# A graph network's third-layer pass: TensorE's step of the maximum chain moves behind the new pair's sums

**Profiler page.** How to read it: one execution, slowest core, us unless ns; L and a number is a source line. 1 busy time by engine, 2 the same in 40 slices (tenths; PEclk the granted TensorE clock), 3 DMA queues, 4 the chain that set the end, 5 groups by cost and what they waited for, 6 DMA issues and landing times. The chain is left out here.

```text
span 3789.7 us, 53960 instructions
## 1 busy us (share of the span) xinstructions
PE 2109.9 (56%) x13884; PEld 1740.4 (46%) x13884; DVE 2606.1 (69%) x6924; ACT 944.5 (25%) x2445; POOL 2196.2 (58%) x2151
## 2 busy tenths in 40 slices
PE   5720566650004610944366565655656688888886
PEld 5520566540003510534356563655655456666654
DVE  2883888999476964487756555554545678888886
ACT  2100001000000000110346542000000367777774
POOL 0877577778316745017477772777773355555562
PEclk7555555775556865565687867777677899999997
DMA  3000233210102201026244442533331588888881
GB/s 129 7 7 22 91 98 98 67 46 3 52 20 51 67 16 61 7 63 196 67 106 106 106 105 73 162 105 105 105 105 57 163 270 246 249 244 247 243 239 36
DMA packets 298159, 401.70 MB, mean 106 GB/s; under 512 B 121253, under 2 KB 218125, under 8 KB 296461
## 3 DMA queue, kind: packets, MB, share of 16 engines
q1 hardware_dynamic: 208152, 219.12, 18.5%
q0 software_dynamic: 87456, 170.60, 17.0%
q10 hardware_dynamic: 2373, 10.00, 0.7%
HBM read 369.49 MB, written 35.15 MB: 107 GB/s over the span
## 5 line engine op out<-in xcount | busy, mean ns | idle before, releaser
L1606 DVE TENSOR_TENSOR acc<-acc,ps 128x256 f32 x832 | 350.9, 422 | 430.9 <-PE ps L1650 424.5
L765 POOL DMA_INDIRECT RECD<-REC,rank_c x416 | 458.3, 1102 | 149.4 <-issue 126.6
L1868 POOL DMA_INDIRECT G<-XLD,src_t_sb x400 | 378.4, 946 | 287.3 <-PE ps L2178 193.6
L1513 POOL DMA_INDIRECT a_G<-H2D,src_t_sb x416 | 402.5, 967 | 187.3 <-issue 126.4
L1650 PE MATMUL ps<-a_OH,a_G 128*128 128x128 f32 x1664 | 300.5, 364 | 208.6 <-DMA a_G<-H2D,src_t_sb 201.3
L1650 PEld LDWEIGHTS ps<-a_OH,a_G 128*128 128x128 f32 x1664 | 291.1, 276 | 218.0 <-issue 210.2
L1513 POOL DMA_INDIRECT ring<-WHD,dsts_t x320 | 303.4, 948 | 141.8 <-issue 93.2
L1650 PE MATMUL ps<-HT,ring 128*128 128x128 f32 x1408 | 247.1, 352 | 153.8 <-ACT ring L1550 150.0
L1650 PEld LDWEIGHTS ps<-HT,ring 128*128 128x128 f32 x1408 | 234.2, 260 | 166.7 <-issue 158.7
L863 PE MATMUL ps<-win_d,X 128*128 128x25 f32 x832 | 187.5, 389 | 138.6 <-DVE X L815 138.6
L1550 ACT ACTIVATE ring<-ring,a_W 128x128 f32<-128x128 f32 x704 | 209.8, 386 | 190.3 <-DMA ring<-WHD,dsts_t 190.3
(11 more groups left out here) (439 smaller groups left out, 4873.8 us busy)
## 6 DMA issues: line engine op xcount, KB each, us to landing
f_XR<-XRD SPq DMA_DIRECT2D x416, 192.0 KB
f_rowb<-LRD SPq DMA_DIRECT2D x104, 256.0 KB, 4.3
sc_lka_picked<-in_src_row_dram SPq DMA_DIRECT2D x26, 512.0 KB
X<-in_src_row_dram SPq DMA_DIRECT2D x26, 512.0 KB
HT<-DLOW SPq DMA_DIRECT2D x52, 256.0 KB
sc_lka_row<-SLOW SPq DMA_DIRECT2D x34, 256.0 KB, 3.3
lk_row<-SLOW SPq DMA_DIRECT2D x30, 256.0 KB
RECD<-REC,rank_c POOLq DMA_INDIRECT x416
```

Source lines behind the costliest of these rows:

```text
L765: e.indirect_dma_start(out=g.RECD[:, :], out_offset=IOA(ap=g.rank_c[:, j:j + 1], axis=0), in_=REC[:, j, :], in_offset=None).then_inc(lande ...
L1513: e.indirect_dma_start(out=G[:, s, i, :], out_offset=None, in_=table, in_offset=IOA(ap=index[:, t:t + 1], axis=0))\
L1606: e.tensor_tensor(w, w, g.ps[i % BANKS][:, 0:D].rearrange("p (h n) -> p h n", h=2), ALU.add).then_inc(added, 1)
L1868: e.indirect_dma_start(out=G[:, t % RING, :], out_offset=None, in_=g.XLD[:, :], in_offset=IOA(ap=g.src_t[:, t:t + 1], axis=0))\
```

**Timings so far.**

| what | value |
|---|---|
| time, median of 3 runs | 3796.0 us (3792.49 to 3801.22) |
| profiled execution | 3791.43 us, span 3789.7 us |
| busy share of the span | PE 56%, DVE 69%, ACT 25%, POOL 58% |
| 3200 to 3400 us | PE busy 177.25 us, DVE 167.53, ACT 148.18, POOL 113.02; DMA share 0.82; granted clock 1.00 |
| 3400 to 3600 us | PE busy 178.37 us, DVE 166.89, ACT 147.72, POOL 112.66; DMA share 0.82; granted clock 1.00 |
| one turn without a chain step, timeline | TensorE's sums start at 3315.48 us, the pair's gather sums (line 2173) at 3317.09 us |

**Reference program.**

```python
def _L3_gnn_ref(x, edge_index, edge_attr, W_l, b_l, W_r, b_r, att, bias):
    ...
    x_l = (x @ W_l + b_l).reshape(n, H, C)
    x_r = (x @ W_r + b_r).reshape(n, H, C)
    src, dst = (edge_index[0], edge_index[1])
    x_j = x_l[src]
    g = jax.nn.leaky_relu(x_r[dst] + x_j, NEG_SLOPE)
    alpha = jnp.einsum('ehc,hc->eh', g, att)
    alpha = alpha + jnp.log(edge_attr)[:, None]
    amax = jax.ops.segment_max(alpha, dst, num_segments=n)
    ex = jnp.exp(alpha - amax[dst])
    denom = jax.ops.segment_sum(ex, dst, num_segments=n)
    alpha = ex / (denom[dst] + 1e-16)
    out = jax.ops.segment_sum(x_j * alpha[..., None], dst, num_segments=n)
    return out.reshape(n, H * C) + bias
```

**Modification.** In TensorE's loop the block of code with the new pair's sums (`if t < ET`) stands before the block with its step of the chain (`if 0 <= c < NC`), which it stood behind. Nothing within the blocks is altered, and the other engines' programs are as before.

```diff
                 for t in range(0, ET + LAG, 2):
                     a, c, u = t - LAG, t // CH - 1, t % CH // 2
+                    if t < ET:
+                        q, z = t // QUAD, Z[t // 2 % 3]
+                        if t % QUAD == 0:
+                            e.wait_ge(win_in[q % XQ], 64 * (q // XQ + 1))
+                            if q >= AQ:
+                                e.wait_ge(landed[q % RQ], 64 * (q // RQ + (1 if q % RQ >= AQ else 0)))
+                        if t >= 6:
+                            e.wait_ge(bent, t - 4)
+                        e.matmul(z[:, :], lhsT=g.ident[:, :], rhs=G[:, t % RING:t % RING + 2, 0:D], start=True,
+                                 stop=False)
+                        if t % QUAD == 0:
+                            e.wait_ge(turned, q + 1)
+                        for n in (t, t + 1):
+                            for k in range(3):
+                                m = e.matmul(z[:, n % 2 * D:(n % 2 + 1) * D], lhsT=OTB[:, n % (2 * QUAD), :],
+                                             rhs=XR[:, n % (XQ * QUAD), k * D:(k + 1) * D], start=False,
+                                             stop=n % 2 == 1 and k == 2)
+                        m.then_inc(summed, 2)
                     if 0 <= c < NC:
                         if u == 1:
                             e.wait_ge(sc_kept, c + 1)
...
                             e.matmul(ROWS[:, 432:448], lhsT=lanes[:, :], rhs=AM[:, 32:48], start=True,
                                      stop=True).then_inc(w_flipped, 1)
-                    if t < ET:
-                        q, z = t // QUAD, Z[t // 2 % 3]
...
-                        m.then_inc(summed, 2)
                     if 0 <= a < ET:
                         e.wait_ge(scaled, a + 2)
                         if a % QUAD == 0:
```

**After the run.** Run time went down by 1.6%.

The changed kernel took 3736.87 us (median of 6 runs, 3733.97 to 3741.57) against 3798.61 us for the kernel before (6 runs, 3792.49 to 3806.64). The ratio is 0.9837, 95% interval 0.9822 to 0.9852: 62 us faster. The forecast was 3751 us, 3726 to 3776.

What follows compares the result with a forecast made beforehand. VectorE was to bound the block at 24.7 us; of TensorE's 2.97 us of waits about 1.8 come back, with 0.3 left for new waits, and 25 x 1.8 = 45 us gives 3751 us, range 3726 to 3776.

Steps and rivals of the forecast that it cites:

- the sums cover the waits: TensorE's four stopping turns: the new pair's matmuls, 1.61 us, should cover every wait for VectorE, the longest 1.16 us.
- VectorE would not suffer from the later transposes: VectorE takes the transposes' result only behind its 0.69 us bending, about twice a 0.33 us transpose, so no wait there.
- VectorE becomes the bound: Third layer's pass: without its wait for sums VectorE needs 24.7 us a block, against 23.9 us for TensorE alone.
- VectorE's recorded wait for sums: VectorE's idle time before bending the new sums, 2.1 us a block, was taken off the block of 26.83 us.
- new waits: Allowance of 0.3 us a block for waits that show up anew, leaving a gain of about 1.8 us.
- TensorE's floor: TensorE alone could do a block in 26.83 - 2.97 = 23.9 us, once its four waits are gone.
- idle time before the small rescaling products: VectorE's 26.0 us of idle time there was said to lie mostly behind its own chain operations and stay.
- 25 blocks gain alike: The order matters in 25 blocks of the third layer's pass, each gaining 1.8 us, 45 us in all.
- The way to the slower side: When VectorE's chain is late, gather sums and ScalarE's copies slip: 0.2 us lost a block, 3801 us; slower had chance 0.02.

**Why the time fell, and why the prediction was right.**

**The main cause.** In the four turns of a block with a step of the maximum chain, TensorE used to stand still until VectorE had finished its part; it now adds up the new pair in that time. A block is eight turns, and the steps stand in u = 1, 2, 4 and 6. TensorE's idle time before these steps fell from 44.3 to 4.4 us in 400 us, and a block of 16 tiles from 26.87 to 24.50 us. With only the steps at u = 4 and u = 6 moved, the kernel was 35 us faster (ratio 0.9909) and a block 1.6 us shorter; the other two steps give the remaining 0.8 us, but only together with these: moved alone they gave nothing (ratio 1.0009), because TensorE's granted clock then fell to half for about 3 us in 17 of 22 blocks. From the first block's transposes to the last's the pass is 61.3 us shorter, which is the whole gain.

**That the sums cover the waits: right, but for a rest at u = 6.** The longest wait was 1.16 us and a pair's sums hold TensorE for 1.61 us. After the change the waits at u = 1 and u = 2 are 0.0, at u = 4 there is 0.8 us left in 400, and at u = 6 3.6 us of 8.2. That one is not covered in full, though it had been shorter (0.55 us a block) than the sums.

**That VectorE would not suffer from the later transposes: right.** It takes their result only behind its bending of the same turn's sums. Its idle time before the first instruction that reads the transposed scores (line 2007), maxima (2018) and carried maxima (2034) was 0.0, 0.5 and 0.0 us in 400 and is 0.0, 0.5 and 0.0. Its idle time before the bending fell from 32.0 to 0.0.

**That VectorE becomes the bound, at 24.7 us a block: wrong, and the term that was mis-sized.** The forecast took VectorE's recorded wait for sums, 2.1 us, from the block of 26.83 us, left 0.3 us for new waits and so had 1.8 us a block, where 2.4 came (26.87 - 24.50). With 1.2 us of work more for VectorE a block lasted 25.08 us, so VectorE alone needs 23.9 us or less. With 1.72 us of work more for TensorE instead, TensorE had no gap at all, and the block less the added work gave 24.0 us: TensorE's floor, which the forecast had at 23.9 us. So the two engines need nearly the same, and the changed kernel's 24.42 us are this floor and 0.4 us in which TensorE still waits for VectorE's weights at u = 6. The 0.3 us that the forecast had left for waits was near this, but it stood on the wrong bound.

Two things were missed in VectorE's estimate. An instruction that is released late also loses its overlap with the one before it, and its recorded idle time leaves that out. The lines show it, the small product and the bending behind it in the turn u = 2, before the change:

```profile
3313.94 0.15 DVE L2081 TENSOR_TENSOR f_kept<-acc,f_AL 128x3 f32<-128x3 f32 x1
3314.51 0.69 DVE L1982 SCALAR_TENSOR_TENSOR f_R<-ps,f_att 128x512 f32<-128x512 f32 x1 [0.42 <-PE ps L2161]
```

and after it:

```profile
3315.85 0.15 DVE L2081 TENSOR_TENSOR f_kept<-acc,f_AL 128x3 f32<-128x3 f32 x1
3315.92 0.68 DVE L1982 SCALAR_TENSOR_TENSOR f_R<-ps,f_att 128x512 f32<-128x512 f32 x1
```

From start to start that is 0.57 and 0.07 us: 0.50 us are gained where 0.42 are recorded as idle. There were about three such waits in a block, which makes an estimated 0.2 us. VectorE's busy time, in which an overlap counts once, fell by more for the same instructions, from 167.53 / 200 x 26.83 = 22.5 to 180.31 / 200 x 24.42 = 22.0 us a block; the rest of that was not traced. The other miss: all idle time before the small rescaling products was counted as staying. What of it, and of the time before the joins, hangs on copied sums and on the joins had room to shrink, as the run with more VectorE work showed (4.1 to 0.2 and 6.1 to 3.0 us in 400).

**That 25 blocks gain alike: short by the first.** The first block's turns have no gather sums until the last of them. TensorE's waits there were 1.15, 1.51, 2.15 and 1.79 us, and its granted clock was at 0.50 for about 3 us behind the last of these (mean of the block 0.93, against 1.00 after the change). The block gained 5.4 us (23.12 to 17.70) rather than 1.8, some 1.1 us of it in TensorE's busy time (16.85 to 15.79 us for the same work). That and 22 times the 0.6 us above are the 17 us by which the gain of 62 us exceeds the forecast 45. So the forecast held by its range: what moved was right, and the bound was not.

**The way to the slower side**, that late steps hold up the gather sums and ScalarE's copies behind them, was forecast to make the time 3801 us if it prevailed, a block 0.2 us longer on the whole. It did not prevail, but it was not nothing. VectorE's idle time that the profile puts down to copies and joins rose from 3.6 + 3.3 + 0.8 us in 400 to 3.4 + 6.1 + 1.6, from 0.5 to 0.7 us a block; that is small beside the 2.4 us gained. The path was in part another one, as one block shows it. ScalarE, in its exponential for the chain (line 1953), now waits for VectorE's difference, 25.0 us in 400 where it had been 1.6, and its copies come late behind that:

```profile
3324.53 0.31 ACT L1953 ACTIVATE f_DE<-f_DE 128x129 f32<-128x129 f32 x1 [1.44 <-DVE f_DE L2038]
...
3329.42 0.16 DVE L2087 TENSOR_TENSOR acc<-f_kept,ps 128x3 f32 x1 [0.21 <-ACT acc L1938]
3330.34 0.16 DVE L2081 TENSOR_TENSOR f_kept<-acc,f_AL 128x3 f32<-128x3 f32 x1 [0.76 <-ACT acc L1938]
```

Between the first of these lines and the copy that releases the last, ScalarE idles for 0.18 us in all. Whether these waits are what keeps the block 0.4 us above TensorE's floor is open; no run tested it.

**What to carry to other kernels.**

When two engines answer each other in a chain, place the independent work between an engine's last step and its wait, and compare its length with the wait. Take a bound after the change as a range: idle time taken from an engine's period leaves it too long, since instructions that start late also lose their overlap, and some of its other waits shrink as well. When added work is to measure an engine's room, count it from start to start in the new trace and not by an instruction's duration (0.59 and not 0.68 us here). Move all the waits of a chain, not the first ones only: of the 1.2 us saved early here 0.5 came back at the next wait, 1.67 us where it had been 1.16.

**What the runs showed of the hardware.**

With the steps at u = 1 and u = 2 alone moved, the kernel did the same work with less total waiting and gained nothing (ratio 1.0009, interval 1.0000 to 1.0019). A wait of 1.6 to 2.0 us at u = 4, once a block, was followed in 17 of 22 blocks by a fall of TensorE's granted clock from 1.00 to 0.50 (2.4 to 1.2 GHz). Blocks whose mean clock was 1.00 lasted 26.1 to 26.5 us, those with 0.94 lasted 27.2 to 27.8. In the kernel before, with waits of 1.14 us or less at u = 4 (one of 1.52) and shorter ones in three other turns, the clock was 1.00 from 3100 to 3650 us. So one longer gap in a block cost more than several short ones of a larger sum.

The gap's length alone does not decide it. Waits of 1.60 or 1.61 us stood before all five blocks without a fall, and waits of 1.60 to 1.62 us before 13 of the 17 with one. In the first block of the kernel before, the clock stayed at 1.00 behind a wait of 2.15 us and fell behind one of 1.79. That the falls come of the gap is read from where they stand; no run here held the work fixed and set the gap's length alone.
